# Transformer block on one core: the values matmuls of attention placed directly behind the scores matmuls

**Profile.** How to read it: one execution, slowest core, us unless ns; L and a number is a source line. 1 busy time by engine, 2 the same in 40 slices (tenths; PEclk the granted TensorE clock), 3 DMA queues, 4 the chain that set the end, 5 groups by cost and what they waited for, 6 DMA issues and landing times.

```text
span 1706.6 us, 35579 instructions
## 1 busy us (share of the span) xinstructions
PE 1679.8 (98%) x11672; PEld 1533.8 (90%) x11672; DVE 1139.2 (67%) x2722; ACT 956.0 (56%) x2165; POOL 507.9 (30%) x743
## 2 busy tenths in 40 slices
PE   6999999999999999999999999999999999999998
PEld 3799999999999999989998888888888999999998
DVE  5788888888888888888733433422347766676676
ACT  4777777777777777777854444443434333333332
POOL 1355555655556555555001211111000000000000
PEclk9999999999999999999999999999999999999999
DMA  9501011110111101112646766767357666667665
GB/s 273 149 29 56 34 49 55 55 55 34 49 55 55 55 29 54 63 57 71 226 156 226 246 229 235 248 224 237 138 185 231 207 219 207 202 217 215 204 210 180
DMA packets 111443, 244.04 MB, mean 143 GB/s; under 512 B 12160, under 2 KB 27276, under 8 KB 111376
## 3 DMA queue, kind: packets, MB, share of 16 engines
q1 hardware_dynamic: 111376, 243.17, 44.1%
HBM read 157.97 MB, written 85.16 MB: 142 GB/s over the span
## 4 chain that ended last, share of the span: by engine, by line
PE 94%; DVE 2%; ACT 1%; DMA 1%; issue 1%; SPq 1%; ACTq 0%; DVEq 0%
PE acc L1599 26%; PE acc L1815 22%; PE q_ps L673 20%; PE y_ps L736 7%; PE pt_ps L703 3%; PE ts_ps L693 3%; PE ts_ps L685 2%; PE tk_ps L685 2%; PE o_ps L709 2%; PE y_ps L653 1%; DMA ada<-ada_b_dram 1%; PE y_ps L610 1%; PE o_ps L711 1%; PE y_ps L723 1%; PE acc L1753 1%
## 5 line engine op out<-in xcount | busy, mean ns | idle before, releaser
L1334 POOL TENSOR_TENSOR rpow<-ssg,minus_half 128x8 f32<-128x8 f32 x128 | 222.4, 1738 | 316.4 <-DVE ssg L1228 316.4
L1815 PE MATMUL acc<-w_hi,a_hi 128*128 128x288 f32 x987 | 293.3, 297 | 1.0 <-DVE a_lo L1953 1.0
L1815 PE MATMUL acc<-w_lo,a_hi 128*128 128x288 f32 x987 | 290.3, 294 | 0.0
L1815 PE MATMUL acc<-w_hi,a_lo 128*128 128x288 f32 x987 | 290.1, 294 | 0.0
L1869 ACT ACTIVATE a_hi<-a_lo_raw 128x896 fp32r<-128x896 f32 x144 | 137.0, 953 | 217.5 <-PE acc L1815 215.5
L1621 ACT ACTIVATE g<-acc,fc_b 128x512 f32<-128x512 f32 (+1 forms) x162 | 102.0, 639 | 230.8 <-PE acc L1599 227.9
L921 ACT ACTIVATE pr<-ts_ps,neg_max 128x128 f32<-128x128 f32 x512 | 145.6, 368 | 96.1 <-DVE neg_max L1181 96.0
L1815 PEld LDWEIGHTS acc<-w_hi,a_hi 128*128 128x128 f32 x987 | 185.5, 188 | 4.5 <-DVE u L1960 3.1
L1815 PEld LDWEIGHTS acc<-w_lo,a_hi 128*128 128x128 f32 x987 | 185.8, 188 | 0.0
L1815 PEld LDWEIGHTS acc<-w_hi,a_lo 128*128 128x128 f32 x987 | 185.7, 188 | 0.0
L1631 DVE TENSOR_TENSOR g<-g 128x256 f32<-128x256 f32 (+1 forms) x81 | 31.9, 394 | 222.8 <-ACT g L1621 222.8
(11 more groups left out here) (210 smaller groups left out, 3962.0 us busy)
## 6 DMA issues: line engine op xcount, KB each, us to landing
a_lo_raw<-gelu_sums SPq DMA_DIRECT2D x144, 384.0 KB, 3.2
gelu_sums<-g SPq DMA_DIRECT2D x63, 768.0 KB, 4.0
xin<-x_dram SPq DMA_DIRECT2D x32, 288.0 KB, 2.9
xres<-x_dram SPq DMA_DIRECT2D x32, 288.0 KB, 3.1
gate<-gate_msa_rows SPq DMA_DIRECT2D x32, 288.0 KB, 4.0
x_after_attention<-x SPq DMA_DIRECT2D x32, 288.0 KB, 2.1
row<-x_after_attention SPq DMA_DIRECT2D x32, 288.0 KB, 4.3
bias<-gated_fc_bias_rows SPq DMA_DIRECT2D x32, 288.0 KB, 4.6
```

Of the source, the lines that this page charges most:

```text
L1334: nc.gpsimd.tensor_tensor(rpow[:, :], ssg[:, :], minus_half[:, :], ALU.pow).then_inc(qk_pow, 1)
L1815: ins = nc.tensor.matmul(acc[:, bank, 0:NH], a[:, s, :], w[:, s, :], start=(k == 0 and j == 0), stop=(k == MP - 1 and j == 2))
```

**Starting point.**

| | before |
|---|---|
| time, median of 3 runs | 1710.12 us (1708.94 to 1711.46) |
| profiled execution: its own time, its span | 1708.42 us, 1706.6 us |
| TensorE matmuls (PE) busy | 1679.8 us, 98% |
| weight loads (PEld) busy | 1533.8 us, 90% |
| VectorE (DVE) busy | 1139.2 us, 67% |
| ScalarE (ACT) busy | 956.0 us, 56% |
| GpSimd (POOL) busy | 507.9 us, 30% |
| chain of work that ended last, share of PE | 94% |
| granted TensorE clock | 0.998 |

**Computes.**

```python
h = modulate(rmsnorm(x, g1, D), scale_msa, shift_msa)
qkv = h @ qkv_w.T + qkv_b
qkv = qkv.reshape(B, N, 3, HEADS, HEAD_DIM).transpose(2, 0, 3, 1, 4)
q, k, v = (qkv[0], qkv[1], qkv[2])
q = rmsnorm(q, qg, HEAD_DIM)
k = rmsnorm(k, kg, HEAD_DIM)
q = q * HEAD_DIM ** (-0.5)
attn = jax.nn.softmax(jnp.einsum('bhqd,bhkd->bhqk', q, k), axis=-1)
o = jnp.einsum('bhqk,bhkd->bhqd', attn, v)
o = o.transpose(0, 2, 1, 3).reshape(B, N, D)
o = o @ proj_w.T + proj_b
x = x + gate_msa[:, None, :] * o
h2 = modulate(rmsnorm(x, g2, D), scale_mlp, shift_mlp)
m = jax.nn.gelu(h2 @ fc1_w.T + fc1_b, approximate=True) @ fc2_w.T + fc2_b
x = x + gate_mlp[:, None, :] * m
```

**Patch.** The block that waits for the operands of the values matmuls and issues them moves up: it stands directly behind the scores (and what the first two batches do there), ahead of the remaining qkv passes, in place of behind them. The order on the other engines stays as it is.

```diff
@@ -759,17 +759,17 @@
                     mlp.fc1_tile(pe, 0, g, 1 if g < 2 else 0)
                 if early == 1 and g < 2:
                     coef_part(2 + g)
-                if run:
-                    qkv(g, parity, BEFORE_SCORES[g], 9)
-                    if g == 0:
-                        pe.wait_ge(h_split, b + 1)
-                    qkv(g, parity, 9, 14)
                 if three:
                     pe.wait_ge(probs_split, u - 2)
                     pe.wait_ge(v_parts, u - 2)
                     if early > 0:
                         pe.wait_ge(o_normed, u - 3)
                     values((g + 1) % 4)
+                if run:
+                    qkv(g, parity, BEFORE_SCORES[g], 9)
+                    if g == 0:
+                        pe.wait_ge(h_split, b + 1)
+                    qkv(g, parity, 9, 14)
                 if early == 0:
                     if g == 0:
                         ada_part(2, y_ps)
```

**Effect.** Run time went up by 1.9%.

| | before | after |
|---|---|---|
| time, median | 1710.42 us (4 runs, 1708.94 to 1711.46) | 1744.66 us (4 runs, 1741.71 to 1746.27) |
| ratio, 95% interval | | 1.0191, 1.0174 to 1.0208 |
| profiled execution: its own time, its span | 1708.42 us, 1706.6 us | 1746.27 us, 1744.5 us |
| PE, share of the chain that ended last | 94% | 85% |

The change costs 34.2 us, twice the 17 us that were forecast. Of the 37.9 us between the two profiled spans, 5.8 us lie ahead of the first scores (47.6 us before, 53.4 us after), where nothing was moved yet; the granted clock there was 0.83 of full speed, as a mean from 20 to 40 us, before and 0.66 after.

A forecast was written before the change was run, and what follows sets the result against it. The prediction took TensorE as the bound. Per batch, 0.74 us of cost in slots 1 and 2 less 0.20 us gained in slots 3 and 0, times 32 batches, gave +17 us: 1727 us, range 1713 to 1737.

The forecast's parts named there:

- The direction: Whole kernel: values matmuls moved ahead of the last qkv passes make it slower, +17 us; chance of slower 0.86.
- TensorE bounds the stage: Where the change acts, TensorE sets the time: 94% of the chain that ended last, loads and matmuls nearly without idle time.
- The waits in slots 1 and 2: Values there wait for pt_lo, split behind qs and ks on ScalarE: 0.53 and 0.52 us, plus an estimated 0.04 us handover.
- The rival that the wait shrinks to nothing by itself: All four slots: split chain shrinks until nothing waits, 0.20 us gap goes: 25 us gained, 1685 us; chance of faster 0.08.
- The gap of 0.20 us ahead of the values loads: Ahead of the first values load: 0.20 us vanishes by the move, taken off each wait in slots 1 and 2.
- 0.10 us of gain in slots 3 and 0: No wait there; half of the 0.20 us gap is given back behind the short scores matmuls, 0.20 us gained a batch.
- Slot 0 taken as equal to slot 3: Slot 0 has slot 3's order, transpose first, so no wait: in slot 3 pt_lo ends at 416.85, wanted at 416.86.
- The sum: A batch: slots 1 and 2 cost 0.74 us, slots 3 and 0 gain 0.20 us; +0.54 us times 32 is +17 us.
- The later end of the qkv results: qkv results come some 0.3 to 0.7 us later, but ScalarE squares them only after exponentials and a copy: counted as nothing.

**Why the prediction had the direction and missed the size.**

The main cause of the measured +34 us: in slots 1 and 2 of the four slots of each batch TensorE reaches the values matmuls too early and stands still until VectorE has made pt_lo, the low part of the probabilities, some 0.52 us each time, 64 times, which makes 33 us. With the same changed order and a wait for pt_hi, the high part, alone (the low part left out of the output) the kernel took 1707.83 us; with the wait, 1744.66 us. With one qkv pass of 0.20 us put between scores and values it took 1729.16 us, with two or three passes 1713.05 us.

1. *The direction, and that TensorE bounds the stage: held.* All but 0.1% of the chain between 300 and 700 us was TensorE's before the change, so what stops it is paid in full.

2. *The waits in slots 1 and 2, forecast as 0.53 and 0.52 us and 0.04 us of handover: held.* From the scores' first load to that of the values it took 1.11 and 1.10 us, 0.53 and 0.51 us more than in the kernel that waits for pt_hi alone; the handover, from the end of pt_lo to the load, took 0.05 and 0.06 us. The chain behind it also ran as said: TensorE transposes the stacks, ScalarE copies qs and ks, then pt_hi, then VectorE makes pt_lo. Before the change ScalarE's copy of qs in slot 2 started at 409.67 us, 0.04 us behind the end of the transposes (409.17 + 0.46 = 409.63 us), so the chain follows TensorE and a slip of TensorE does not shorten it:

```profile
409.17 0.46 PE L685 MATMUL ts_ps<-ident_r,stack 128*108 128x128 f32 x4
```

   The rival that the wait shrinks to nothing by itself, at 1685 us, fell with it: the loads waited for pt_lo in half of the slots, 0.49 us each. TensorE's passes behind the values stood still with them. The Trainium skill, "PSUM — Partial Sum Buffer", section "Engine vs sequencer instructions", says that matmuls start and complete in program order, while a weight load can overlap matmuls in flight. The trace agrees: in slot 1, from the first scores matmul at 400.17 us to the first values matmul at 401.10 us, no qkv matmul starts, and no load of one does either.

3. *The gap of 0.20 us ahead of the values loads, taken as time to be won back: this is the step that failed.* The prediction took 0.20 us off each wait in slots 1 and 2 and counted 0.10 us of gain in slots 3 and 0, a half for which it had no row. These terms are 32 x (2 x 0.20 + 2 x 0.10) = 19 us; without them its waits and handovers alone give 32 x 2 x 0.57 = 36 us. The kernel with the changed order and no wait for pt_lo shows what it is worth: ratio 0.998, 3.4 us over 128 slots, 0.03 us a slot. The weight loads stood idle there, TensorE did not: the last qkv matmul (432 columns) was running. The first values matmul started with its load, 0.20 us behind that matmul (418.35 - 418.15), and 0.20 us is the pace of the qkv matmuls among themselves, so there was nothing to win. Before, slot 3:

```profile
417.95 0.19 PEld L673 LDWEIGHTS q_ps<-wq_y,h_lo 128*128 128x128 f32 x1
...
418.15 0.36 PE L673 MATMUL q_ps<-wq_y,h_lo 128*128 128x432 f32 x1
...
418.35 0.10 PEld L709 LDWEIGHTS o_ps<-v,pt_hi 128*128 128x128 f16 x1 [0.21 <-issue]
...
418.66 0.53 PEld L723 LDWEIGHTS y_ps<-ident,o 128*128 128x128 f32 x5
```

   After, slot 3, where the transposes' loads now stand directly behind that pass:

```profile
414.86 0.19 PEld L673 LDWEIGHTS q_ps<-wq_y,h_lo 128*128 128x128 f32 x1
415.05 0.66 PEld L723 LDWEIGHTS y_ps<-ident,o 128*128 128x128 f32 x5
```

   No idle time is shown, but the same five loads take 0.66 us in place of 0.53, though each is as short as before (median 140 ns against 142 ns): they stand further apart, and 0.13 us of the 0.20 are back. Behind the scores another 0.06 us go: the next load came 0.45 us (416.86 - 416.41) behind the scores' first one before, and 0.51 us where the values follow. That makes 0.19 of 0.20 us in this slot. In slot 0 the idle time comes back as such: in the changed order without the wait for pt_lo the projection's loads behind the last qkv pass stand idle for 0.23 us, now until VectorE's ot_lo (the low part of the attention output).

```profile
423.89 0.19 PEld L673 LDWEIGHTS q_ps<-wq_y,h_lo 128*128 128x128 f32 x1
424.31 0.83 PEld L736 LDWEIGHTS y_ps<-wp_hi,ot_hi 128*128 128x128 f32 x6 [0.23 <-DVE ot_lo L1278]
```

4. *Slot 0 taken as equal to slot 3: off by a little.* No row of slot 0 stood behind it. pt_lo ends there just as it is wanted (0.60 us behind the scores' first load, against 0.59), and the values come 0.14 us later than without that wait. With the values moved in slots 0 and 3 alone the kernel took 1712.6 us (ratio 1.0012, interval 0.9997 to 1.0027), so the two slots cost nothing to 4.6 us, where 6 us of gain were counted; by the scores' loads, first to last, attention was 2.9 us longer. Why 0.13 us pass there between the end of pt_lo and the load, and 0.05 us in slots 1 and 2, stays open.

5. *The sum.* Forecast: 32 x (2 x 0.37 - 2 x 0.10) = 17 us. With the measured terms: 32 x (0.53 + 0.51 + 0.14 - 4 x 0.03) = 34 us, against 34.2 us measured. This sum is no test of its own, as the 0.03 us is what the kernel without the wait gained and the waits are those of one batch. The wait as a whole is measured by the two kernels of the same order: by the scores' loads, first to last, 798.7 - 765.1 = 33.6 us, or 1.05 us a batch, where the rows of the one batch add up to 1.18; which of them does not reach the time in full is not shown. The later end of the qkv results, counted as nothing, shows nothing: once the wait is taken away no cost remains.

**What to carry to other kernels.**

To move work earlier on the engine that sets the time, compare the end of its slowest operand with the moment it would now be wanted, slot by slot, and count that wait in full. Don't set against it a gap in the weight loads: look first whether a matmul runs in it; if so, a load is waiting for TensorE, and the time turns up again at the next loads (0.19 of 0.20 us in slot 3 here). If an operand is late by a known amount, that much independent work put ahead of its reader is enough: here three passes of 0.20 us cover the wait of 0.52 us (1713.05 us, against 1711.7 us with all seven or eight passes ahead).

**What was not expected of the hardware.**

The busy time that the profile gives for the weight loads can rise with no work added. From 200 to 700 us it was 467.20 us (4010 loads) before and 476.80 us (4014 loads) in the changed order without the wait for pt_lo, while the scores' loads, first to last, spanned 766.7 and 765.1 us. It is the time in which at least one load runs. The loads did not get longer (the 105 of the transposes of o have a median of 142 ns before and 140 ns there); they overlap less.

The Trainium skill, "Perfetto Trace Analysis", section "Identifying the Most-Contended Engine", takes the summed time of the LDWEIGHTS slices over the window, with the share of peak arithmetic, as the measure of how close TensorE is to its peak, and matmul busy time as a poor one. Summed load by load the two traces have 628.9 and 629.5 us in these 500 us, 126% of the window both times, since the loads overlap: the page's sum did not move, as the work did not. The share of time with a load running moved from 93.4% to 95.4%, with attention 1.6 us shorter, so a step of 2% in that share says little on its own.
